# New tables of beats for the two repeated slots of a fused cross-attention block

### What is the reference?

```python
x = layer_norm(hidden_states, ln1_g, ln1_b)
q, k, v = split(x @ c_attn_w + c_attn_b)
a = attention(q, k, v, causal)                        # self attention
hidden_states = merge_heads(a) @ attn_proj_w + attn_proj_b + hidden_states
x = layer_norm(hidden_states, lnx_g, lnx_b)
q = x @ q_attn_w + q_attn_b
k, v = split(encoder_hidden_states @ x_kv_w + x_kv_b)
a = attention(q, k, v, extra_bias=scorer_logits, tril_diag2)   # cross attention
hidden_states = hidden_states + merge_heads(a) @ x_proj_w + x_proj_b
x = layer_norm(hidden_states, ln2_g, ln2_b)
h = gelu_tanh(x @ fc_w + fc_b)
return hidden_states + (h @ mlp_proj_w + mlp_proj_b)
```

### What does the change do?

Both tables of `PLAN` are drawn up anew: the same items, at other beats and in part in another order. The tables in `UNUSUAL` are written in another order and line length, but each beat holds the same items in the same order. No instruction, tile or buffer changes. A number is the beat, `<` means the item of the iteration before.

```diff
 PLAN = {
-    "X": """7:dq2.1< 7:dk2.1< 31:dq1.0 43:dk1.0 1:L1 2:ma.3 4:m.3 8:v2.0 9:v2.1 11:t1.0 12:ta2.0 13:ta2.1 14:t1.1 15:p2.0
-            17:p2.1 18:R2 19:q1.0 22:q1.1 24:k1.0 26:k1.1 26:t2.0 27:t2.1 31:f.0 33:u.0 33:f.1 35:u.1
-            35:f.2 36:G.0 38:y.0 38:u.2 38:f.3 39:R3 41:u.3 41:f.4 42:G.1 43:u.4 43:f.5 44:y.1 46:u.5
-            46:f.6 46:G.2""",
-    "Y": """7:dq1.1 7:dk1.1 31:dk2.0 43:dq2.0 0:u.6 0:y.2 0:f.7 0:dR 2:u.7 3:G.3 5:y.3 4:R1 8:v1.0 8:v1.1 11:tc.0 12:ta1.0
-            14:tc.1 14:ta1.1 16:p1.0 17:p1.1 20:k2.0 21:k2.1 22:ma.0 24:m.0 26:tx.0 27:tx.1 29:q2.0
-            32:q2.1 35:ma.1 37:m.1 43:ma.2 45:m.2""",
+    "X": """1:ma.3 2:L1 3:m.3 5:v2.0 7:dk2.1< 10:v2.1 11:ta2.0 12:ta2.1 12:dq2.1< 14:t1.0 14:p2.0 15:t1.1 18:p2.1
+            20:q1.0 23:k1.0 25:q1.1 25:dq1.0 26:t2.0 28:t2.1 30:k1.1 30:f.0 31:R2 35:f.1 36:f.2 36:u.0 38:u.1 38:f.3
+            39:dk1.0 40:G.0 40:u.2 41:y.0 41:u.3 41:f.4 42:f.5 42:R3 44:u.4 44:u.5 46:G.1 46:G.2 47:y.1 47:f.6""",
+    "Y": """2:y.2 2:dR 2:R1 4:dk1.1 4:u.6 5:f.7 5:v1.0 9:u.7 9:G.3 11:v1.1 12:tc.0 14:y.3 14:ta1.0 14:ta1.1 17:tc.1
+            18:p1.0 18:p1.1 19:k2.0 21:k2.1 24:ma.0 24:dq1.1 24:m.0 25:tx.0 26:tx.1 28:dk2.0 30:q2.0 33:q2.1 36:ma.1
+            41:m.1 44:ma.2 45:m.2 46:dq2.0""",
 }
```

More of the change, by code:

```diff
@@ L104 @@
+    "Y": """2:y.2 2:dR 2:R1 4:dk1.1 4:u.6 5:f.7 5:v1.0 9:u.7 9:G.3 11:v1.1 12:tc.0 14:y.3 14:ta1.0 14:ta1.1 17:tc.1
+            18:p1.0 18:p1.1 19:k2.0 21:k2.1 24:ma.0 24:dq1.1 24:m.0 25:tx.0 26:tx.1 28:dk2.0 30:q2.0 33:q2.1 36:ma.1
+            41:m.1 44:ma.2 45:m.2 46:dq2.0""",
 }
 UNUSUAL = {
-    ("Y", -1): """0:dq1.1 0:dk1.1 8:v1.0 8:v1.1 9:L1> 10:t1.0> 11:t1.1> 38:q1.0> 39:q1.1> 41:k1.0> 42:k1.1>
-            45:dq1.0> 46:dk1.0>""",
+    ("Y", -1): """0:dq1.1 0:dk1.1 8:v1.0 8:v1.1 9:L1> 10:t1.0> 11:t1.1> 38:q1.0> 39:q1.1> 41:k1.0> 42:k1.1> 45:dq1.0>
+            46:dk1.0>""",
@@ L109 @@
     ("X", 0): """0:dR 2:v1.0 3:v1.1 5:tc.0 6:tc.1 7:dq1.1 7:dk1.1 18:k2.0 20:k2.1 22:R1 31:dk2.0""",
[L110 to L126, removed]
+    ("Y", 0): """""",
+    ("X", 1): """0:dk2.1< 1:L1 8:v2.0 9:v2.1 10:t1.0 11:t1.1 12:ta1.0< 13:ta1.1< 14:p1.0< 15:p1.1< 18:tx.0< 19:tx.1<
+            20:R2 21:q2.0< 22:q2.1< 23:dq2.0< 23:dq2.1< 25:k1.0 27:k1.1 31:dk1.0 34:q1.0 36:q1.1 43:dq1.0""",
@@ new lines @@
+    ("X", NB - 1): """2:ma.3 4:m.3 7:dq2.1< 7:dk2.1< 8:v2.0 9:v2.1 12:ta2.0 13:ta2.1 15:p2.0 17:p2.1 18:R2 20:tc.0 21:tc.1
+            23:k2.0 25:k2.1 26:t2.0 27:t2.1 31:dk2.0 31:f.0 33:u.0 33:f.1 35:u.1 35:f.2 36:G.0 38:y.0 38:u.2 38:f.3
+            39:R3 41:u.3 41:f.4 42:G.1 43:u.4 43:f.5 44:y.1 46:u.5 46:f.6 46:G.2""",
+    ("Y", NB - 1): """0:u.6 0:y.2 0:f.7 0:dR 2:u.7 3:G.3 4:R1 5:y.3 8:dk2.1 8:v2.0> 9:v2.1> 12:ta1.0 13:ta1.1 14:p1.0 15:p1.1
+            18:tx.0 19:tx.1 21:q2.0 22:q2.1 23:dq2.0 23:dq2.1 26:ma.0 28:m.0 35:ma.1 37:m.1 38:ma.2 40:m.2""",
@@ new lines @@
+    ("X", NB): """0:ma.3 0:m.3""",
+    ("Y", NB): """12:ta2.0 13:ta2.1 15:p2.0 17:p2.1 18:R2 24:t2.0 25:t2.1 28:f.0 30:u.0 30:f.1 32:u.1 32:f.2 33:G.0 35:y.0
+            35:u.2 35:f.3 36:R3 38:u.3 38:f.4 39:G.1 40:u.4 40:f.5 41:y.1 43:u.5 43:f.6 43:G.2 45:u.6 45:y.2 45:f.7""",
+    ("X", NB + 1): """0:u.7< 0:G.3< 1:y.3< 3:ma.0< 3:m.0< 5:ma.1< 5:m.1< 8:ma.2< 8:m.2< 9:ma.3 9:m.3 12:ta2.0 12:ta2.1 12:p2.0
+            12:p2.1 12:t2.0 12:t2.1 12:f.0 12:f.1 12:u.0 12:u.1 12:f.2 12:G.0 12:R3 12:u.2 12:f.3 12:y.0 12:u.3
+            12:G.1 12:f.4 12:u.4 12:y.1 12:f.5 12:u.5 12:G.2 12:f.6 12:y.2 12:u.6 12:f.7 12:u.7""",
```

### What does the profiler show before the change?

One profiled execution on the slowest core, in us unless ns is written; L12 is line 12 of the kernel. 1 busy time (PEld: TensorE's weight loads), 2 busy tenths in 40 slices (PEclk: granted clock), 3 DMA queues, 4 the chain that ended last, 5 costly groups with the idle time before them and its releaser, 6 DMA issues.

```text
span 1181.9 us, 20170 instructions
## 1 busy us (share of the span) xinstructions
PE 1050.8 (89%) x7104; PEld 631.7 (53%) x7104; DVE 795.3 (67%) x1898; ACT 605.6 (51%) x1154; POOL 447.1 (38%) x818
## 2 busy tenths in 40 slices
PE   5677889898899999998899999999899997898877
PEld 2244545464566545674466645674466644564545
DVE  3557657877866877667867777767876777565223
ACT  1135445556654575446654565545654574456422
POOL 5213434535443523435344533435342424224120
PEclk9778989999999999999999999999999999999989
DMA  6893376372344536262254536263253411400000
GB/s 179 102 147 67 90 124 95 54 99 31 60 63 70 72 56 91 38 92 46 53 71 69 73 50 97 38 87 51 47 77 64 61 54 37 60 15 2 9 9 18
DMA packets 58007, 77.28 MB, mean 65 GB/s; under 512 B 11813, under 2 KB 32373, under 8 KB 57846
## 3 DMA queue, kind: packets, MB, share of 16 engines
q1 hardware_dynamic: 57908, 76.00, 41.0%
HBM read 17.45 MB, written 4.19 MB: 18 GB/s over the span
## 4 chain that ended last, share of the span: by engine, by line
PE 61%; DVE 13%; ACT 10%; issue 5%; DMA 5%; SPq 3%; POOL 2%; DVEq 0%; POOLq 0%; ACTq 0%
PE dense L564 17%; PE dense L558 14%; PE pv_out L638 11%; PE scores L624 8%; DVE row_max L842 5%; PE max_scores L604 5%; PE dense L552 3%; DMA k_stack<-parts_k 3%; PE max_scores L607 3%; SPq L523 2%; ACT probs L731 2%; ACT inner L757 2%; DVE rest_k L875 1%; ACT parts_q L753 1%; DVE max_parts L851 1%
## 5 line engine op out<-in xcount | busy, mean ns | idle before, releaser
L731 ACT ACTIVATE probs<-scores 128x512 f32<-128x512 f32 (+3 forms) x768 | 381.0, 530 | 313.9 <-PE scores L624 310.0
L842 DVE TENSOR_REDUCE row_max<-max_scores 128x1 f32<-128x512 f32 (+6 forms) x1024 | 443.9, 481 | 125.3 <-PE max_scores L607 123.6
L1010 POOL TENSOR_SCALAR_AFFINE_SELECT probs<-probs 128x256 f32<-128x256 f32 x512 | 217.9, 444 | 487.1 <-ACT probs L731 486.0
L624 PE MATMUL scores<-q_stack,k_stack 101*128 101x512 bf16 (+6 forms) x1024 | 269.5, 305 | 32.5 <-ACT probs L731 23.2
L604 PE MATMUL max_scores<-k_stack,q_stack 99*128 99x384 bf16 (+5 forms) x768 | 215.3, 281 | 21.8 <-DVE row_max L842 15.4
L607 PE MATMUL max_scores<-k_stack,q_stack 127*128 127x128 bf16 (+2 forms) x1024 | 185.8, 222 | 0.0
L638 PE MATMUL pv_out<-probs,v_ones 128*32 128x512 f32 (+6 forms) x2048 | 167.2, 444 | 0.0
L564 PE MATMUL dense<-mlp_w,inner 128*128 128x256 f32 x512 | 124.0, 389 | 10.0 <-DVE rest_k L875 4.5
L624 PEld LDWEIGHTS scores<-q_stack,k_stack 101*128 101x128 bf16 x1024 | 89.2, 98 | 79.4 <-ACT probs L731 44.4
L607 PEld LDWEIGHTS max_scores<-k_stack,q_stack 127*128 127x128 bf16 x1024 | 92.4, 100 | 69.5 <-issue 37.1
L604 PEld LDWEIGHTS max_scores<-k_stack,q_stack 99*128 99x128 bf16 x768 | 75.9, 99 | 96.7 <-issue 46.3
(11 more groups left out here) (86 smaller groups left out, 1202.3 us busy)
## 6 DMA issues: line engine op xcount, KB each, us to landing
q_stack<-parts_q SPq DMA_DIRECT2D x192, 128.0 KB
k_stack<-parts_k SPq DMA_DIRECT2D x192, 128.0 KB, 6.3
x_in<-in_x SPq DMA_DIRECT2D x8, 512.0 KB, 8.7
x_in<-in_ctx SPq DMA_DIRECT2D x8, 512.0 KB, 9.2
hidden<-in_x SPq DMA_DIRECT2D x8, 512.0 KB, 6.2
out_y<-hidden SPq DMA_DIRECT2D x32, 128.0 KB, 1.7
k_stack<-inner SPq DMA_DIRECT2D x6, 208.0 KB
q_stack<-max_rows SPq DMA_DIRECT2D x64, 8.0 KB
```

Source lines behind the costliest of these rows:

```text
L624: last = pe.matmul(scores[:, part % EXP_BANKS, c0:c0 + w], keys[0:KALL, head, kb * P:(kb + 1) * P], queries[0:KALL, head, q0:T], start=Tru ...
L731: nc.scalar.activation(probs[:, head % (2 * GH), c0:c0 + w], scores[:, part % EXP_BANKS, 0:w], ACT.Exp, scale=SCALE).then_inc(exp_done, 1)
L842: last = nc.vector.tensor_reduce(row_max[:, g % 2, c:c + 1], max_scores[:, part % MAX_BANKS, c0:c0 + W[q]], AX.X, ALU.max)
L1010: nc.gpsimd.affine_select(out=v, in_=v, compare_op=ALU.is_ge, fill=0.0, base=q0 - kb * P + LAST[at.kind], pattern=[[0, 2], [1, P]], channe ...
```

### What were the times without the change?

| what | value |
|---|---|
| time, median of 3 runs | 1184.89 us |
| span of the profiled execution | 1181.9 us |
| mean granted TensorE clock | 0.973 |
| TensorE busy (matmul) | 1050.8 us, 89% |
| VectorE busy | 795.3 us, 67% |
| ScalarE busy | 605.6 us, 51% |
| GpSimd busy | 447.1 us, 38% |
| period of one X slot with one Y slot, iterations 3 to 6 | 133.8 us |
| TensorE in the chain that ended last | 61% |

### What did the forecast say?

TensorE was taken to set the time in the repeated slots; 3.2 us of waits less about 1 us given back made 2.2 us a pair, over five and a half pairs about 12 us: 1184.9 to 1173 us, range 1158 to 1189.

### Faster or slower?

Run time went down by 2.3%.

The kernel after takes 1157.54 us (1156.1 to 1158.64), against 1184.77 us before: a ratio of 0.9774, 95% interval 0.976 to 0.9788, so 27 us or 2.3% faster. The profiled execution spans 1156.4 us (1181.9 before).

A forecast was written before the change was run, and what follows sets the result against it.

The forecast's parts named there:

- 3.2 us of vanishing waits per pair: TensorE waits in a repeated pair: 1.2 us behind the row maxima, 1.1 and 0.9 us behind remainders; most expected to go.
- 1 us given back: Tanh steps G.1 and G.2 sharing beat 46, f.6 evacuation and square next: about 1 us lost per pair.
- The step that took busy time as fixed: TensorE busy 126.43 of a pair's 133.80 us, so reordering the same work can win at most 7.4 us.
- The two remainders: TensorE waits of 1.1 and 0.9 us per pair behind rest_k; spreading k1.1, q2, q1 and t2 halves should mostly end them.
- The residual addition: R1 on GpSimd holds VectorE's 16-column cast, TensorE waits 1.2 us; R1 at beat 2 should mostly end this.
- the named danger: Crowded beats 44 to 47 plus dq1.0 ahead of beat 31's row maxima cost 4.2 us a pair: 1190 us; slower, chance 0.20.

### Why was the prediction right and wrong?

The measured outcome, 27 us less, comes from the repeated pairs of slots (one X and one Y slot): each fell from 133.8 to 126.6 us, because TensorE stands less between matmuls. The main cause is the new places of the dense items, that is of the transposes, projections and MLP products on TensorE: with them alone put back the kernel took 1175.9 us, and a pair grew by 4.4 of the 7.2 us. The gelu steps with the first MLP product f are the second: with them alone put back it took 1170.5 us, a pair 2.7 us longer. That second kernel also shows the dense items from the other side: old gelu places, new dense places, and a pair 4.5 us shorter than before the change. The residual additions and the stack loads add nothing to a pair (0.2 and 0.1 us with either put back). The four differences make 7.4 us, so they nearly add up.

**Faster was right, the size was not.** The prediction was 12 us less: it summed 3.2 us of vanishing waits per pair (1.2 for the row maxima behind a residual addition, 2.0 for two remainders) and 1 us given back, times five and a half pairs. The 3.2 us did vanish. What failed is the rest of the sum, 2.2 us net where a pair won 7.2. The crowded beats 44 to 47, with the tanh steps G.1 and G.2 in one beat, were taken to cost 1 us; instead the waits for exponentials fell by 1.0 us a pair, and the one at beat 46 of an X slot from 0.8 to 0.3 us. Three small waits, 1.0 us together (row maxima 0.6, others 0.4), stood at nothing in the sum and went. TensorE's busy time stood as fixed and fell by 1.85 us. Together that is 4.85 of the 5.0 us that were missing. That the total came out at 27 us and not at five and a half times 7.2 us is due to the first new Y slot and to the start, told below.

**The step that took busy time as fixed was wrong.** The prediction said that a new order can win at most the 7.4 us a pair in which TensorE is not busy. The bound was not passed, but only by luck: 7.2 us were won while 2.0 us of idle time stayed, because busy time itself fell from 126.43 to 124.58 us with the same instructions at the same clock. About 1.0 us of this is the overlap of matmul records that every wait breaks: a wait of 0.79 us put two matmuls 0.95 us further apart, and six waits of ten are gone. What the other 0.85 us are is open. The Trainium skill, "Perfetto Trace Analysis", section "Tensor Engine Instruction (MATMUL, LD_WEIGHTS)", says that the end of a matmul in the profile is computed and not observed. So the 0.16 us of overlap rest on modelled ends; the starts, and with them the 0.95 us, do not.

**The two remainders: right, and shown.** The prediction said that projections closely followed by other dense items wait for their remainders on VectorE (what is left of a projection after its bf16 part is taken off), and that spreading them ends this. The dense items share two PSUM banks in turn, so an item waits until the item two before it has been read. Of the items it named, k1.1 with the transpose t2.1 is one such place; no wait row of the steady period before stands at q1 or q2, and the second place, the MLP product ma.0 one beat behind k2.1, it did not name. With ma.0, k1.1 and t2.1 alone put back the kernel took 1164.6 us, with waits of 0.8 us in X and 0.9 us in Y for the remainder, and slots longer by 1.0 and 0.8 us.

**The residual addition: the cause was right, the remedy was not needed.** Before, R1 on GpSimd did hold the cast of the row maxima, 1.92 instead of 0.17 us, and TensorE stood 1.2 us. The Trainium skill, "SBUF — State Buffer", section "SBUF: two separate sides", says that VectorE and GpSimd share a pair of ports, and that a VectorE operation in a two-port mode or with two SBUF inputs and a GpSimd operation take it in turn, each for its whole length; the cast that ended within 0.03 us of the addition agrees. With all three additions put back the kernel took 1156.1 us and the Y slot 61.72 us, as after: the addition then held a gelu step that the new table puts ahead of the last row maxima (2.50 instead of 0.72 us), and TensorE had f.7 and the first projection of the values to do meanwhile. The wait did not return either with the dense items put back, or with the gelu steps put back, R1 being at beat 2 in both. So no one of the three groups is needed to end it; whether one alone is enough, R1 moved by itself in the kernel before above all, was not tried.

**The largest effect of a small move was not in the sum.** It is the places of the two projections of the values, v1.0 at beat 5 and v1.1 at beat 11, just behind the tanh step G.3 of beat 9. In the kernel after, v1.1 keeps TensorE busy for 1.94 us while the tanh step runs. With both back at beat 8 the kernel took 1169.4 us and a Y slot 2.1 us more: TensorE did both projections while ScalarE stood for 3.1 us without scores, and then waited 2.0 us behind the tanh step. The two were moved together, so their shares are not known. The tanh step at beat 9 pays in the Y slot only together with the dense places: without them the slot was 64.6 us, as before the change (64.7 us).

**The stack loads were the named danger, at another place.** The prediction feared the load dq1.0 ahead of the row maxima of beat 31; in the steady pairs TensorE waits for no load. But just before the first Y slot with the new table, the old table of the slot ahead still issues dq1.0 at beat 43; the load of k1.1 followed it, now ahead of the row maxima. TensorE waited 3.8 us for these, and its clock then fell to half for some microseconds. That slot grew by 6.9 us where the later Y slots fell by 3.0. With the eight loads put back, k1.1 behind the row maxima among them, it took 55.2 instead of 61.2 us and the kernel 1152.8 us. So this part of the change costs about 5 us. The stretch before this slot executes the same instructions in both kernels and was 3.4 us longer after the change; the clock matches that, since it stood at half for 51.2 instead of 44.4 us there. Why it did is open.

### What carries over to other kernels?

Where engines run one fixed list in order, place long matmul items so that each covers another engine's long step (here a projection of 1.94 us over a tanh of 1.06 us), and keep an item that claims a bank away from the one whose evacuation goes through two engines: one beat behind it, it waited 0.8 to 0.9 us, three beats behind it, not at all. The beats alone do not decide it: the transposed row maxima of beat 31 claim the bank of k1.1 one beat behind it and do not wait, with the 1.9 us of f.0 between. Do not take the busy time of TensorE in a trace as fixed when you bound what a new order can win; here it fell by 1.85 us a pair. Rank the places by putting groups of them back, and read the effect from one steady slot, not from the total. Check a new steady table in the first slot where it meets an old one: what was issued just before differs there.

### What did the runs show of the hardware?

A short stand can cost twice. After TensorE's wait of 3.8 us in the first Y slot with the new table the granted clock lay at 0.50 from 207 to 212 us. With both value projections at beat 8 the five Y slots from Y2 to Y6 had the same wait of 2.0 us; it was followed by a stretch at half clock in Y4 and Y6 (mean clock 0.97, 65.50 us) and by none in the other three (Y5: 1.00, 63.86 us): 1.6 us for the same table.

An addition of about 2.4 us on GpSimd lengthened an operation beside it on VectorE in each of three kernels: before the change a cast of 16 columns took 1.92 instead of 0.17 us, with the additions put back one gelu step took 2.50 instead of 0.72 us, and after the change another took 2.53 instead of 1.22 us. Only the first made TensorE wait.
